# Group norm with linear attention on one core: outputs of an image started early in its period, stores on ScalarE's queue, statistics in two batches

## What was changed

- Period order on TensorE: all eight last sum pairs of image p-1 come first, then four chunks of projection around the transpose of the sum and `product_vk`. Six outputs follow, one behind every two projected chunks of the first half, two more between the halves, and eight in the second half, each behind two projected chunks and with a sum pair. VectorE, ScalarE and GpSimd are put in the order that goes with it.
- Stores go out from ScalarE's queue at fixed places between its copies; those of the last image are shared by SyncE's and ScalarE's queues. The loads stay with SyncE, but half of the first image's go out from ScalarE.
- Statistics have two batches of eight chunks. VectorE adds up the means of a batch (`msum`), and GpSimd the squares (`esum`), so a mean, variance or channel product is one matmul in place of four.

```diff
-    BATCH = 4
+    BATCH = 8
...
-    LATE = 2
-    SLOTS = G + 1
+    LATE = 1
+    EARLY = 4
+    SLOTS0 = (G - EARLY) // 2
+    SLOTS1 = G // 2
...
                 if c == SCRATCH // PART:
                     sp.wait_ge(s_wc, 2 + CC)
-                load(1, c)
-
-            for p in range(1, IMAGES + 1):
-                for c in range(PARTS + LOAD_LAG):
-                    if c < PARTS:
-                        sp.wait_ge(s_done, (p - 1) * G + (c + 1) * PART)
-                        store(p - 1, c)
-                    if p + 1 < IMAGES and c >= LOAD_LAG:
-                        sp.wait_ge(s_y[c - LOAD_LAG], p * R * 16)
-                        load(p + 1, c - LOAD_LAG)
-
+                load(1, c, (0, 2, 1, 3))
+
+            for p in range(1, IMAGES - 1):
+                for c in range(PARTS):
+                    sp.wait_ge(s_y[c], p * R * 16)
+                    load(p + 1, c, (0, 2, 1, 3))
+
+
+            for c in range(PARTS):
+                sp.wait_ge(s_done, (IMAGES - 1) * G + (c + 1) * PART)
+                for r in (0, 1):
+                    sp.dma_start(rows(out_v, IMAGES - 1, c, r), part(IMAGES - 1, c, r)).then_inc(s_y[c], 16)
...
+                pool.wait_ge(s_dev, done + 4)
+                nc.gpsimd.tensor_tensor(e, d2, e, ALU.add).then_inc(s_dev, 1)
+                pool.wait_ge(s_dev, done + 5)
+                nc.gpsimd.tensor_tensor(ehalf[:, batch(b), :], e2[:, batch(b), 0:2], e2[:, batch(b), 2:4], ALU.add)\
+                    .then_inc(s_dev, 1)
+                pool.wait_ge(s_dev, done + 6)
+                nc.gpsimd.tensor_tensor(esum[:, batch(b)], ehalf[:, batch(b), 0], ehalf[:, batch(b), 1], ALU.add)\
+                    .then_inc(s_e2, 1)
...
             def scaled_deviations(p):
-                a = scale_a[p % 2][:, :].unsqueeze(2).broadcast_to([P, G, PIECES])
-                nc.gpsimd.tensor_tensor(adev[:, :, :], dev[:, :, :], a, ALU.mult).then_inc(s_adev, 1)
+
+                nc.gpsimd.tensor_scalar(adev[:, :], neg_mean[p % 2][:, :], float(PIECES), 1.0, ALU.mult, ALU.mult)\
+                    .then_inc(s_adev, 1)
+                pool.wait_ge(s_adev, 3 * p + 1)
+                nc.gpsimd.tensor_tensor(adev[:, :], adev[:, :], msum[:, :], ALU.add).then_inc(s_adev, 1)
+                pool.wait_ge(s_adev, 3 * p + 2)
+                nc.gpsimd.tensor_tensor(adev[:, :], adev[:, :], scale_a[p % 2][:, :], ALU.mult).then_inc(s_adev, 1)
...
+            deviations(0, 0)
+            fold(0, 0)
             for p in range(IMAGES + 1):
-                if p < IMAGES:
-                    for b in range(BATCHES - LATE, BATCHES):
-                        deviations(p, b)
-                        fold(p, b)
+                first, tail = p == 0, p == IMAGES
+                if not first:
+                    for g in range(0, 6):
+                        residual(p - 1, g)
+                if not tail:
+                    deviations(p, 1)
+                    fold(p, 1)
                     pool.wait_ge(s_table, (p + 1) * BATCHES)
                     scaled_deviations(p)
-                if p > 0:
-                    for g in range(5):
+                if not first:
+                    for g in range(6, 11):
                         residual(p - 1, g)
-                if p < IMAGES:
+                if not tail:
                     ksum_times_beta(p)
-                if p > 0:
-                    for g in range(5, G):
+                if not first:
+                    for g in range(11, G):
                         residual(p - 1, g)
                 if p + 1 < IMAGES:
-                    for b in range(BATCHES - LATE):
-                        deviations(p + 1, b)
-                        fold(p + 1, b)
+                    deviations(p + 1, 0)
+                    fold(p + 1, 0)
...
+            def store(p, c, groups):
+                act.wait_ge(s_done, p * G + (c + 1) * PART)
+                for r in groups:
+                    act.dma_start(rows(out_v, p, c, r), part(p, c, r)).then_inc(s_y[c], 16)
+
+            for c in range(PARTS):
+                for r in (2, 3):
+                    act.dma_start(part(0, c, r), rows(x_v, 0, c, r)).then_inc(s_x[0][c], 16)
...
             for p in range(IMAGES + 1):
-                if p > 0:
+                first, tail = p == 0, p == IMAGES
+                stores = not first and not tail
+                if not first:
                     for e in range(2):
                         k_out(p - 1, 1, e)
                     kT_taken(p - 1, 1, 0)
+                    if p > 1:
+                        store(p - 2, PARTS - 1, (2, 0, 3, 1))
+                    kT_taken(p - 1, 1, 1)
                     q_out(p - 1, 1)
-                    kT_taken(p - 1, 1, 1)
+                    sum_taken(p - 1)
                     bias_of_v(p - 1)
-                if p < IMAGES:
-                    mean_taken(p, 2)
-                    variance_taken(p, 2)
-                    mean_taken(p, 3)
-                if p > 0:
-                    sum_taken(p - 1)
-                if p < IMAGES:
-                    variance_taken(p, 3)
+                if not tail:
+                    mean_taken(p, 1)
+                    variance_taken(p, 1)
+                if stores:
+                    store(p - 1, 0, (2, 0, 3, 1))
+                if not tail:
                     shifts_taken(p)
+                if stores:
+                    store(p - 1, 1, (2, 0, 3, 1))
+                if not tail:
                     bias_taken(p)
                     k_out(p, 0, 0)
                     ksum_taken(p)
                     k_out(p, 0, 1)
                     q_out(p, 0)
-                    if p == 0:
+                    if first:
                         for c in range(CC):
                             act.wait_ge(s_wt, 2 + c)
                             nc.scalar.activation(WvT[:, c, :], ps_ring[:, c % 2, :], ACT.Copy).then_inc(s_wc, 1)
-                    for f in range(FILLS):
-                        kT_taken(p, 0, f)
+                    kT_taken(p, 0, 0)
+                if stores:
+                    store(p - 1, 2, (2, 0, 3, 1))
+                    store(p - 1, 3, (2, 0, 3, 1))
+                if not tail:
+                    kT_taken(p, 0, 1)
+                if stores:
+                    store(p - 1, 4, (2, 0, 3, 1))
+                    store(p - 1, 5, (2, 0, 3, 1))
                 if p + 1 < IMAGES:
-                    for b in range(BATCHES - LATE):
-                        mean_taken(p + 1, b)
-                        variance_taken(p + 1, b)
+                    mean_taken(p + 1, 0)
+                if stores:
+                    store(p - 1, 6, (2, 0, 3, 1))
+                if p + 1 < IMAGES:
+                    variance_taken(p + 1, 0)
+                if tail:
+                    for c in range(PARTS):
+                        store(p - 1, c, (2, 3))
...
-                pe.wait_ge(s_bn, p * G + (b + 1) * BATCH)
-                for h in range(HALVES):
-                    for k in range(2):
-                        last = nc.tensor.matmul(ps_misc[:, 0:BATCH], group_mean[:, :],
-                                                bn[:, batch(b), h, 1 + 3 * k], start=(h + k == 0), stop=(h + k == 2))
-                last.then_inc(s_misc, 1)
+                pe.wait_ge(s_msum, p * BATCHES + b + 1)
+                nc.tensor.matmul(ps_misc[:, 0:BATCH], group_mean[:, :], msum[:, batch(b)], start=True, stop=True)\
+                    .then_inc(s_misc, 1)
             def variance_product(p, b):
                 misc_free(("var", p, b))
                 pe.wait_ge(s_e2, p * BATCHES + b + 1)
-                for k in range(PIECES):
-                    last = nc.tensor.matmul(ps_misc[:, 0:BATCH], group_mean[:, :], e2[:, batch(b), k],
-                                            start=(k == 0), stop=(k == PIECES - 1))
-                last.then_inc(s_misc, 1)
+                nc.tensor.matmul(ps_misc[:, 0:BATCH], group_mean[:, :], esum[:, batch(b)], start=True, stop=True)\
+                    .then_inc(s_misc, 1)
...
             def channel_product(p):
                 misc_free(("chan", p))
-                pe.wait_ge(s_adev, p + 1)
-                for k in range(PIECES):
-                    last = nc.tensor.matmul(ps_misc[:, 0:G], same_chan[:, :], adev[:, :, k],
-                                            start=(k == 0), stop=(k == PIECES - 1))
-                last.then_inc(s_misc, 1)
+                pe.wait_ge(s_adev, 3 * (p + 1))
+                nc.tensor.matmul(ps_misc[:, 0:G], same_chan[:, :], adev[:, :], start=True, stop=True)\
+                    .then_inc(s_misc, 1)
...
             for p in range(IMAGES + 1):
                 first, tail = p == 0, p == IMAGES
                 if not first:
                     transpose_k(p - 1, 1, 0)
-                for j in range(4):
+                    for i in range(EACH):
+                        sum_pair(p - 1, 1, i)
+                        if i == 1:
```

(199 more changed lines are left out.)

5 lines of the change are left out of this document (1 added, 4 removed).

## The computation

```python
# x: (16, 512, 64, 64) fp32; per image C = 512 channels, n = 4096 points; D = 64
def _L0_conv_ref(x, Wq, bq, Wk, bk, Wv, bv, gamma):       # x is the normalised image here
    xf = x.reshape(b, c, n)
    q = einsum('bcn,dc->bdn', xf, Wq) + bq[None, :, None]
    k = einsum('bcn,dc->bdn', xf, Wk) + bk[None, :, None]
    v = einsum('bcn,oc->bon', xf, Wv) + bv[None, :, None]
    vk = einsum('bcn,bdn->bcd', v, k)
    out = einsum('bcd,bdn->bcn', vk, q)
    return gamma * out + x
# _gn: group norm, 32 groups of 16 channels, eps 1e-5, no scale or shift
x = x + _L0_conv_ref(_gn(x), Wq, bq, Wk, bk, Wv, bv, gamma)
```

## The kernel as it stood

| | before |
|---|---|
| time, median of 3 | 1708.39 us (1706.78 to 1713.82) |
| the profiled execution's own time | 1701.25 us |
| its span | 1699.5 us |
| TensorE matmul busy | 1419.5 us (84%) |
| VectorE busy | 942.5 us (55%) |
| ScalarE busy | 282.9 us (17%) |
| GpSimd busy | 573.1 us (34%) |
| DMA queue q1: packets' time, share of 16 engines | 56.6% |
| mean granted TensorE clock | 0.919 |
| HBM read, written | 135.79 MB, 134.22 MB |

### Profiler output for the unedited kernel

How to read it: one execution, slowest core, us unless ns; L and a number is a source line. 1 busy time by engine, 2 the same in 40 slices (tenths; PEclk the granted TensorE clock), 3 DMA queues, 4 the chain that set the end, 5 groups by cost and what they waited for, 6 DMA issues and landing times.

```text
span 1699.5 us, 26950 instructions
## 1 busy us (share of the span) xinstructions
PE 1419.5 (84%) x11092; PEld 539.2 (32%) x11092; DVE 942.5 (55%) x1120; ACT 282.9 (17%) x614; POOL 573.1 (34%) x1116
## 2 busy tenths in 40 slices
PE   4888897888979889798896988879888797888985
PEld 3442242423424233242332423324232342423421
DVE  4354746546465564645637465464664646546464
ACT  3212120211202112030121201212012120211210
POOL 3125161342603325143251422515134161342604
PEclk9989899897998989989898998989989899897998
DMA  9804918449084581926729276390854918459056
GB/s 233 200 1 117 254 36 252 135 141 256 25 253 120 163 234 54 264 79 198 200 85 257 56 222 175 116 259 23 248 149 130 257 30 255 122 144 251 27 174 199
DMA packets 83179, 271.80 MB, mean 160 GB/s; under 512 B 16752, under 2 KB 16752, under 8 KB 83056
## 3 DMA queue, kind: packets, MB, share of 16 engines
q1 hardware_dynamic: 83056, 270.08, 56.6%
HBM read 135.79 MB, written 134.22 MB: 159 GB/s over the span
## 4 chain that ended last, share of the span: by engine, by line
PE 47%; DMA 14%; DVE 14%; SPq 12%; ACT 7%; issue 5%; POOL 0%; DVEq 0%; ACTq 0%
PE ps_p L549 19%; DMA X<-in_x_dram 14%; PE ps_S L573 11%; DVE X L731 8%; PE ps_ring L603 6%; SPq L215 6%; SPq L219 6%; DVE bn L700 4%; ACT k_rows L408 4%; PE ps_misc L516 3%; PE ps_misc L560 2%; DVE xT L708 2%; PE ps_misc L508 2%; ACT q_rows L413 2%; PE ps_ring L583 1%
## 5 line engine op out<-in xcount | busy, mean ns | idle before, releaser
L549 PE MATMUL ps_p<-X,W_fold 32*128 32x512 f32 x4096 | 566.0, 651 | 17.1 <-ACT q_rows L413 17.1
L700 DVE BATCH_NORM_STATS2 bn<-X 128x6 f32<-128x512 f32 x512 | 320.7, 672 | 236.1 <-DMA X<-in_x_dram 236.0
L603 PE MATMUL ps_ring<-q_rows,VK 64*32 64x512 f32 x3936 | 289.5, 645 | 160.6 <-DVE X L731 159.4
L731 DVE TENSOR_TENSOR X<-ps_ring,X 128x1024 f32<-128x1024 f32 x246 | 298.9, 1215 | 159.1 <-PE ps_ring L603 159.0
L708 DVE STREAM_TRANSPOSE xT<-X 128x1024 f32<-128x1024 f32 x256 | 312.8, 1232 | 108.5 <-PE ps_S L573 107.5
L316 POOL TENSOR_SCALAR X<-X,scale_a,beta 128x1024 f32<-128x1024 f32 x256 | 302.6, 1199 | 42.1 <-issue 42.1
L573 PE MATMUL ps_S<-xT,kT 128*64 128x512 f32 x1024 | 293.2, 677 | 11.0 <-ACT kT L421 11.0
L549 PEld LDWEIGHTS ps_p<-X,W_fold 32*128 32x128 f32 x4096 | 183.2, 192 | 312.7 <-issue 280.0
L282 POOL TENSOR_SCALAR e<-bn 128x16 f32<-128x16 f32 x64 | 13.4, 209 | 691.7 <-ACT neg_mean L355 691.7
L603 PEld LDWEIGHTS ps_ring<-q_rows,VK 64*32 64x32 f32 x3936 | 46.0, 107 | 362.2 <-DVE X L731 328.1
L355 ACT ACTIVATE neg_mean<-ps_misc 128x4 f32<-128x4 f32 x64 | 11.1, 174 | 873.9 <-PE ps_misc L508 873.9
(11 more groups left out here) (65 smaller groups left out, 591.8 us busy)
## 6 DMA issues: line engine op xcount, KB each, us to landing
X<-in_x_dram SPq DMA_DIRECT2D x512, 256.0 KB, 5.3
out_dram<-X SPq DMA_DIRECT2D x512, 256.0 KB, 3.8
X<-in_L_conv_Wv_dram SPq DMA_DIRECT2D x1, 1024.0 KB, 24.8
bv_all<-in_L_conv_bv_dram SPq DMA_DIRECT2D x1, 256.0 KB, 7.2
X<-in_L_conv_Wq_dram SPq DMA_DIRECT2D x1, 128.0 KB, 2.4
X<-in_L_conv_Wk_dram SPq DMA_DIRECT2D x1, 128.0 KB, 3.3
b_raw<-in_L_conv_bq_dram SPq DMA_DIRECT2D x1, 0.2 KB, 7.4
b_raw<-in_L_conv_bk_dram SPq DMA_DIRECT2D x1, 0.2 KB, 7.1
```

The lines of the kernel that those rows point to most:

```text
L549: mm = nc.tensor.matmul(ps_p[:, r, :], W_fold[r * Q:(r + 1) * Q, g, :], X[p % 2][r * Q:(r + 1) * Q, g, h * TN:(h + 1) * TN], start=(g == 0 ...
L603: nc.tensor.matmul(banks[r * Q:(r + 1) * Q, h, :], VK[h * D:(h + 1) * D, g * Q:(g + 1) * Q], q_rows[p % 2][h * D:(h + 1) * D, r, :], start ...
L700: last = nc.vector.bn_stats(bn[:, g, h, :], X[p % 2][:, g, h * TN:(h + 1) * TN])
L731: nc.vector.tensor_tensor(y, out_banks(p, g), y, ALU.add).then_inc(s_done, 1)
```

## Forecast, written ahead of the run

TensorE was taken to bound each period's first part and DMA the second; with outputs spread, 80 us of TensorE plus stalls make 90 us, 15 x 13 = 195 us off, about 1510, with a shorter start 1500 us, range 1440 to 1590.

## On the chip

The edit saved 17.0% of the run time.

| | before | after |
|---|---|---|
| time, median | 1710.31 us (1706.78 to 1713.82) | 1419.95 us (1418.52 to 1422.77) |
| ratio | | 0.8304, 95% interval 0.828 to 0.8329 |
| span of the profiled execution | 1699.5 us | 1419.4 us |
| TensorE busy, idle (span less busy) | 1419.5, 280.0 us | 1250.4, 169.0 us |
| VectorE busy | 942.5 us (55%) | 946.8 us (67%) |

The change takes 290 us off, 17%. Of the 280.1 us that the span lost, 169.1 are TensorE's busy time and 111.0 its idle time. By periods, 15 x 17.9 = 268.5 us, and the start and end give about 12.

The account below looks back on a forecast made before the run.

Parts of the forecast that it names:

- TensorE bounds the first part, something else the second; spreading the outputs lifts it.: Image period: TensorE nearly always busy first, packed outputs and transfers after; starting outputs 20 to 25 us in lifts that limit.
- That something is DMA work, about 60 us a period.: Second part of the period: DMA 84% to 96% busy; about 60 us of transfers per period, no limit once spread.
- The products give 7.7 us per period and the channel product 0.8.: Small matmuls on TensorE: two per image for sixteen save 7.7 us per period, plus 0.8 of the channel product.
- 80 us of TensorE per period.: TensorE's busy time per image, 88.7 us before, falls to about 80 us through the cheaper products.
- 10 us of stalls: TensorE's remaining waits: about 5 us at period start for k, 2.5 at the mean product, 2.5 for transfers and copies.
- The term for transfers: Stall share per period: about 2.5 us for transfers crowding the second half and copies held behind stores.
- Fifteen periods of 103.1, a start and end of 153.: Whole span before: transposes of an image's sum 103.1 us apart, so fifteen periods take about 1547 of 1699.5 us.
- the sum per period: Image period of the changed kernel: TensorE's work and stalls together take 90 us, 13 less than before.
- The way to slower: ScalarE stops at stores, copies and loads come late, period closes into a 107 us ring: 1765 us; slower chance 0.05.

Follow-up runs that it names:

- run 144: Not a run label: in the whole run of the kernel before, 144 of the 1024 sum matmuls took about 1067 ns.

## Review

### Why the prediction missed: the direction held, the size was too small

**Main cause of the 290 us: the order of the period.** With the order changed, but the stores on SyncE's queue and the small products repeated to their old number, the kernel took 1550 us against 1712 (ratio 0.903), and the 160.6 us that TensorE waited for VectorE's results before an output became 9.8. One pair of output banks in PSUM, TensorE's result memory, goes to and fro between the two engines. In the old order one projected chunk lay between outputs, and VectorE in its fixed order also waited for loads that hung on results only a few outputs older: a lap of 15.7 us for four outputs, 3.93 us each. In the new order an output of the second half has two projected chunks and a sum pair beside it, and chunk k's statistics come six results after its own, not five. The chain of the changed kernel runs on TensorE there, one output per 3.95 us as before, but with twice the projection in that time:

```profile
581.03 1.02 PE ps_ring L634 x16
582.04 1.01 PE ps_S L604 x4
583.05 1.93 PE ps_p L580 x16
584.98 1.02 PE ps_ring L634 x16
586.00 1.01 PE ps_S L604 x4
587.01 1.93 PE ps_p L580 x16
588.94 1.02 PE ps_ring L634 x16
```

The outputs of the first half, which the old order didn't have there, ride along at 2.95 us each. Which part of the new order opened the ring, the work beside each output, the six early outputs or the one result more before the statistics, was not separated.

**The cheap products are the second cause, and the order makes them pay.** One matmul per batch for mean and variance took 119 us off in the new order with stores on SyncE's queue (1550 to 1431 us; 992 recorded matmuls fewer). In the old order it took off 55 us (1713 to 1658; 864 fewer, as that kernel keeps four batches), and the wait at the outputs grew by 35 us. **The stores on ScalarE's queue** gave about 11 us (1431 to 1420), at the edge of what was measured.

Point by point:

- *TensorE bounds the first part, something else the second; spreading the outputs lifts it.* Right. *That something is DMA work, about 60 us a period.* Only in part. Halving the bytes of every store and of the loads from image 2 on took 97 us off the old order and made no difference in the new, but left 116.6 of its 160.6 us of output waits. The changed kernel moves 290 GB/s in a stretch of 32 us without TensorE waiting for a transfer there, where the old moved 259 in as long a stretch and did wait. It was a ring of latency through store, load and statistics, not throughput.
- *The products give 7.7 us per period and the channel product 0.8.* Nearly right: 26.0 us in three periods became 4.9, 7.0 each, and the channel product 3.2 became 1.2, 0.7 each. That it counts nearly in full was shown by repeating them: 129.8 us of work back, 124.6 us of span.
- *80 us of TensorE per period.* Mis-sized; it is 232.7 / 3 = 77.6. The prediction let every other matmul cost what it cost before. Over three periods the projection went from 106.0 to 101.2 us and the sum pairs from 55.0 to 51.0, 2.9 us per period together. The trace shows two causes. In the second half before, chunks of projection stood alone between outputs, and in the chain a lone one takes 1.07 us (567.70 us, 8 matmuls) where two in a row take 1.93 (583.05 us in the changed kernel, 16 matmuls). For sixteen lone chunks that is 17.1 against 15.4 us, an estimate of 1.7 us per period beside the 1.6 measured. The sum pairs follow the clock. Before, the first eight sum matmuls of a period fell into a stretch at half clock (1.2 GHz; 0.50 granted from 514.7 to 523 us, behind 12 us of output waits in which TensorE was busy for 8.52) and took 1061 to 1113 ns each. In the whole run 144 of the 1024 took about 1067 ns and the others 613 on average. In the changed kernel 14 took about 1006 ns and the others 616. The lone chunk in the chain before, and the eight sum matmuls (least, median and greatest ns):

```profile
567.70 1.07 PE ps_p L549 x8
...
L573 PE MATMUL ps_S<-xT,kT x8: 1061/1061/1113, 519.0 to 521.6; 128*64 128x512 f32 x8
```

- *10 us of stalls: 5 at the start of a period, 2.5 at the mean product, 2.5 for transfers and late copies.* Mis-sized; they are 7.1 us. TensorE's waits over three periods of the changed kernel (engine, line, awaited: us in total, times, longest):

```profile
PE ps_misc L544 <- DVE msum L740: 9.6, 3, 3.2
PE ps_misc L591 <- ACT k_rows L421: 7.1, 6, 1.9
PE ps_S L604 <- ACT kT L434: 2.1, 3, 0.7
PE ps_ring L634 <- DVE X L771: 1.8, 3, 0.6
```

  Per period that is 3.2 us at the mean product, 3.1 for k and its copies and 0.6 at outputs. The mean product cost a little more than the 2.5 forecast and k less than 5. The term for transfers should have been nothing: with half the bytes the changed kernel took 1415.41 us.
- *Fifteen periods of 103.1, a start and end of 153.* The mean was 102.2, so start and end held 167 us; they became 155. Reading one interval instead of the first and the last hid 0.9 us per period.

The step that failed is thus the sum per period: 90 us forecast, 84.3 measured; 2.4 of the 5.7 us are in TensorE's work, 2.9 in stalls (the three periods that these were read from take 84.7 us each, which is the rest). Times 15 that is 85 us; the start and end, 150 us in the forecast and 155 measured, give 5 back, and the miss is 80. *The way to slower, copies late on ScalarE behind its stores and a closed ring of 107 us,* did not happen in the changed kernel. Part of it ran in the kernel **before**, where VectorE waited for loads behind stores in a ring, and the new order opened that. Another part showed in the old order with cheap products and stores on ScalarE's queue: TensorE's wait for the copy of k grew from 39.4 to 108.0 us, and the kernel took 1668 us, against 1658 with the stores on SyncE's.

On latency: "DMA: Bandwidth & Descriptors" in the Trainium skill, section on the anatomy of one DMA, puts about 2.0 us of a transfer issued by GpSimd down as a fixed part, independent of size. These transfers are of other queues and in flight with others, but the runs are of that size: half the bytes took a store of the kernel before from a median of 3.8 to 2.9 us from issue to landing, and a load from 5.3 to 3.8. Continued in a straight line to no bytes, an estimate, that leaves 2 x 2.9 - 3.8 = 2.0 and 2 x 3.8 - 5.3 = 2.3 us; in the changed kernel (4.4 to 3.0, and 5.1 to 4.0) it leaves 1.6 and 2.9. The ring shrank accordingly by less than its bytes: a lap of 15.7 us became 13.7.

### What to carry to other kernels

A DMA share of 0.9 beside idle compute doesn't say that bandwidth is the limit: follow the chain through one lap, and if it closes (result, store, load, statistics, result), put more independent work between the hand-overs, or more results between a buffer's release and its next use (this change did both, and they were not told apart). Cut work on the engine that bounds after the change, not before: nearly the same cut was worth 119 us in one order and 55 in the other. When a change takes an engine's waits away, leave room in the range for its instructions to get shorter too: before, eight matmuls of a period ran at half clock behind its output waits. And look at the spread behind a mean: the 677 ns of the sum matmuls were 613 for most and 1067 for one in seven.

### What the runs showed of the hardware that was not expected

- Halving the bytes of the kernel before, with every TensorE instruction kept, cut TensorE's busy time by 45 us (1419.5 to 1374.1) beside 49 us of idle time; the mean granted clock was 0.951 instead of 0.919. In the changed kernel the same halving left clock (0.940 and 0.944) and busy time (1250.4 and 1248.4 us) alone. Before, stretches in the crowded part show a clock below full after slices in which TensorE had idled (580 to 590 us busy 5.68 and 590 to 600 us 7.76, then 0.66 at 600 to 610). By the mean clocks an estimate of 138 us of full-speed time was withheld before (0.081 of 1699.5 us) and 85 us in the changed kernel (0.060 of 1419.4 us). That waits cost a second time in this way fits all of it, but no run isolated it.
- The sum pairs' matmuls took 677 ns on average before and 621 in the changed kernel, with a median of 593 in both. The difference lies in how many of them met a stretch at half clock, 144 and 14 of 1024, and not in running eight pairs in a row: in the changed kernel pairs that stand alone between a projection and an output took 592 to 643 ns each (577 to 598 us), and so did the ones in a row (592 to 644 ns from 613 us on).
- A chunk of projection alone between outputs takes 1.07 us in the chain, and two in a row 1.93, both at full clock.
